# Graph and mixer layers on one core: the mixer output of a node tile placed one or two edge groups later, with doubled buffers

## What was changed

The output matmuls move from group b + 6 to b + 7, or to b + 8 where another tile has its bound sum at b + 7, since both use the same part of the bank. The divided rows `rr` and the bound row `ff` have two buffers, taken by turns. The last tile starts at group 89 (91 before), and the others are spread anew between group 11 and it, so that most start up to two groups earlier. The output offsets come to 8, 8, 8, 7 and so on by turns; the last tile's output is at group 96 (97 before). The squares `osq` keep a single buffer, and ScalarE's wait before it overwrites them follows the output to its new place.

```diff
-SECOND0, SECOND1 = FACTORS + 4, GR - 7
+SECOND0, SECOND1 = FACTORS + 4, GR - 9
 SECOND = [SECOND0 + o * (SECOND1 - SECOND0) // (T - 1) for o in range(T)]
...
-MIXED = [b + 6 for b in SECOND]
+MIXED = [b + 7 + (b + 7 in TOTAL) for b in SECOND]
...
-            KD * TD, KQ * P, 4 * D, KD * D, KD * D, 2 * D, D, KQ, 6 * KQ, 20 * P, 2 * P, 2 * KQ * P, P, 4 * P, 4 * P, 4 * P, 3 * P,
+            KD * TD, KQ * P, 4 * D, KD * D, KD * D, 2 * D, D, KQ, 6 * KQ, 20 * P, 2 * P, 2 * KQ * P, P, 4 * P, 4 * P, 8 * P, 3 * P,
...
-        ks, sq, oo, osq, rr, ff = (v3(a, P) for a in (ks_, sq_, oo_, osq_, rr_, ff_))
+        ks, sq, oo, osq, ff = (v3(a, P) for a in (ks_, sq_, oo_, osq_, ff_))
+        rr = rr_.rearrange("p (s j n) -> p s j n", s=2, j=4)
...
             def mixer_eps(o):
                 act.wait_ge(S("mix_f"), o + 1)
-                nc.scalar.activation(ff[:, 2, :], ff[:, 0, :], ACT.Sqrt, scale=1e-30).then_inc(S("mix_eps"), 1)
+                nc.scalar.activation(ff[:, 2, :], ff[:, o % 2, :], ACT.Sqrt, scale=1e-30).then_inc(S("mix_eps"), 1)
 
             def mixer_length(o):
                 act.wait_ge(S("mix_o"), o + 1)
                 if o > 0:
                     act.wait_ge(S("sum"), MIXED[o - 1] + 1)
-                nc.scalar.activation(osq_, rr_, ACT.Square).then_inc(S("mix_osq"), 1)
+                nc.scalar.activation(osq, rr[:, o % 2, :, :], ACT.Square).then_inc(S("mix_osq"), 1)
...
             def mixer_out(o, bank):
                 pe.wait_ge(S("mix_o"), o + 1)
                 for j in range(4):
-                    nc.tensor.matmul(mixed_rows(bank), rr[:, j, :], wres[:, j, :], start=j == 0, stop=j == 3)
-                nc.tensor.matmul(mixed_scalars(bank)[:, 1:2], ff[:, 0, :], ident[:, 0:1], start=True, stop=True)
+                    nc.tensor.matmul(mixed_rows(bank), rr[:, o % 2, j, :], wres[:, j, :], start=j == 0, stop=j == 3)
+                nc.tensor.matmul(mixed_scalars(bank)[:, 1:2], ff[:, o % 2, :], ident[:, 0:1], start=True, stop=True)
...
             def mixer_bound(o, bank):
-                nc.vector.tensor_scalar(ff[:, 0, :], bank[:, 3 * P:4 * P], 1.0 / A2, 1.0, ALU.mult, ALU.max)\
+                nc.vector.tensor_scalar(ff[:, o % 2, :], bank[:, 3 * P:4 * P], 1.0 / A2, 1.0, ALU.mult, ALU.max)\
                     .then_inc(S("mix_f"), 1)
...
             def mixer_divide(o):
-                at = hh[:, o % 2, :, :]
+                at, r = hh[:, o % 2, :, :], rr[:, o % 2, :, :]
                 v.wait_ge(S("mix_eps"), o + 1)
-                ch(nc.vector.tensor_tensor(rr, at[:, 6:10, :], ff[:, 2:3, :].to_broadcast((P, 4, P)), ALU.add))
-                ch(nc.vector.reciprocal(rr, rr))
+                ch(nc.vector.tensor_tensor(r, at[:, 6:10, :], ff[:, 2:3, :].to_broadcast((P, 4, P)), ALU.add))
+                ch(nc.vector.reciprocal(r, r))
                 v.wait_ge(S("mix_r"), o + 1)
-                ch(nc.vector.tensor_tensor(rr, rr, oo, ALU.mult))
-                nc.vector.tensor_tensor(rr, rr, PS[:, 4, :].rearrange("p (j n) -> p j n", n=P), ALU.mult)\
+                ch(nc.vector.tensor_tensor(r, r, oo, ALU.mult))
+                nc.vector.tensor_tensor(r, r, PS[:, 4, :].rearrange("p (j n) -> p j n", n=P), ALU.mult)\
                     .then_inc(S("mix_o"), 1)
```

## The program it belongs to

```python
# graph step
messages = edge_val[:, None] * embeddings[edge_src]
neighbor_emb = jax.ops.segment_sum(messages, edge_dst, num_segments=embeddings.shape[0])
interaction_emb = neighbor_emb * embeddings
side_emb = (neighbor_emb + interaction_emb) @ W2.T + b2
out = leaky_relu(embeddings @ W1.T + b1 + side_emb); out / max(norm(out), 1e-12)
# mixer step
h = relu(batchnorm(conv1d(logmap0(proj(x)), w_qkv)))
t = logmap0(proj(expmap0(h)))
s = conv1d(conv1d(t, w_dw), w_pw)
t2 = logmap0(proj(expmap0(concat(t, s))))
q, k, v = relu(q of t2), relu(k of t2), v of t2       # per head of 32
vk = jnp.einsum('ngdl,ngel->ngde', v, k)
out = jnp.einsum('ngde,ngdl->ngdl', vk, q)
out = out / (jnp.sum(v, -1, keepdims=True) + ATT_EPS)
ft = conv1d(logmap0(proj(expmap0(out))), w_res) + b_res
fx = proj(expmap0(ft))
# layer 0
x = x + graph(xn) + mixer(xn)
```

## Baseline

| | |
|---|---|
| time, median of 3 runs | 1916.45 us (1908.52 to 1917.47) |
| profiled execution, its own time | 1920.97 us |
| its span | 1919.2 us |
| mean granted clock of TensorE | 0.858 |
| TensorE (PE) busy | 1559.3 us, 81% of the span |
| TensorE weight loads (PEld) busy | 1431.9 us, 75% |
| VectorE (DVE) busy | 975.5 us, 51% |
| ScalarE (ACT) busy | 634.8 us, 33% |
| GpSimd (POOL) busy | 996.1 us, 52% |
| DMA, mean over the span | 88 GB/s |

### Profiler output for the unedited kernel

How to read it: one execution, slowest core, us unless ns; L and a number is a source line. 1 busy time by engine, 2 the same in 40 slices (tenths; PEclk the granted TensorE clock), 3 DMA queues, 4 the chain that set the end, 5 groups by cost and what they waited for, 6 DMA issues and landing times. The chain is left out here.

```text
span 1919.2 us, 29521 instructions
## 1 busy us (share of the span) xinstructions
PE 1559.3 (81%) x10110; PEld 1431.9 (75%) x10110; DVE 975.5 (51%) x2903; ACT 634.8 (33%) x1810; POOL 996.1 (52%) x970
## 2 busy tenths in 40 slices
PE   2998898888788771999759999989999737999960
PEld 1898887878778771777648988988889726999960
DVE  8226667676676755223355666432332165333437
ACT  2334454454445432343351220221212101333322
POOL 4557665665556531600027566777777434555423
PEclk9989888898888865999966776989999758999985
DMA  6223222222222211000043222343434292222233
GB/s 211 81 72 95 86 84 69 84 83 71 78 67 83 75 44 55 1 0 0 0 154 104 84 83 80 116 121 105 119 106 120 67 347 63 69 70 70 70 119 124
DMA packets 87206, 169.36 MB, mean 88 GB/s; under 512 B 20303, under 2 KB 49274, under 8 KB 87069
## 3 DMA queue, kind: packets, MB, share of 16 engines
q0 software_dynamic: 43776, 119.60, 21.4%
q1 hardware_dynamic: 42945, 47.39, 7.4%
q10 hardware_dynamic: 348, 0.60, 0.1%
HBM read 145.82 MB, written 21.70 MB: 87 GB/s over the span
## 5 line engine op out<-in xcount | busy, mean ns | idle before, releaser
L435 POOL DMA_INDIRECT work<-xs_table,tables x392 | 381.4, 973 | 333.2 <-issue 299.5
L435 POOL DMA_INDIRECT work<-xn_table,tables x392 | 400.2, 1021 | 284.6 <-PE PS L452 153.3
L448 PE MATMUL PS<-work 128*128 128x80 f32 x3136 | 445.6, 304 | 36.0 <-DVE work L1928 17.4
L448 PEld LDWEIGHTS PS<-work 128*128 128x128 f32 x3136 | 434.4, 220 | 45.2 <-issue 20.0
L461 DVE TENSOR_TENSOR big<-big,PS 128x240 f32 (+1 forms) x196 | 71.1, 363 | 295.6 <-PE PS L448 186.5
L897 ACT ACTIVATE work<-work,tables 128x80 f32<-128x80 bf16 x392 | 109.1, 351 | 225.7 <-DVE work L1761 225.6
L1058 ACT ACTIVATE work<-PS,work 128x128 f32<-128x128 f32 x200 | 56.4, 372 | 220.8 <-PE PS L1377 220.7
L1103 ACT ACTIVATE work<-PS,f0r 128x128 f32<-128x128 f32 x256 | 73.2, 369 | 155.2 <-PE PS L1477 155.2
L1477 PEld LDWEIGHTS PS<-tables,work 128*128 128x128 f32 x1024 | 121.0, 194 | 2.7 <-issue 1.1
L1477 PE MATMUL PS<-tables,work 128*128 128x128 f32 x1024 | 121.3, 277 | 0.7 <-DVE work L2150 0.7
L1489 PE MATMUL PS<-work 128*128 x512 | 119.4, 379 | 0.0
(11 more groups left out here) (424 smaller groups left out, 2658.4 us busy)
## 6 DMA issues: line engine op xcount, KB each, us to landing
big<-in_f_w SPq DMA_DIRECT2D x1, 8192.0 KB, 25.5
work<-in_f_w SPq DMA_DIRECT2D x1, 8192.0 KB, 34.7
work<-expert_rows SPq DMA_DIRECT2D x5, 1280.0 KB, 11.8
work<-xn_table,tables POOLq DMA_INDIRECT x392
work<-xs_table,tables POOLq DMA_INDIRECT x392
xn_table<-MB SPq DMA_DIRECT2D x5, 640.0 KB, 3.3
xs_table<-MB SPq DMA_DIRECT2D x5, 640.0 KB, 3.3
token_rows<-MB SPq DMA_DIRECT2D x5, 640.0 KB, 3.8
```

What stands on the lines that cost most here:

```text
L435: nc.gpsimd.indirect_dma_start(out=gath[:, g % B, j, :], out_offset=None, in_=dram, in_offset=bass.IndirectOffsetOnAxis(ap=idx[:, GR - 1 - ...
L448: ins = nc.tensor.matmul(PS[:, 5 + g % 2, k * W:(k + 1) * W], gath[:, g % B, j, k * P:(k + 1) * P], oh[:, g % RINGS[layer], j, :], start=j ...
```

## On the chip

Faster: a run takes 4.9% less time than it did.

The changed kernel takes 1819.45 us (1816.23 to 1819.96), against 1912.49 us for the kernel before, run beside it. The ratio is 0.9511, with a 95% interval of 0.9476 to 0.9546: 93 us, or 4.9%, faster. The profiled execution has a span of 1814.4 us (1919.2 before) at a mean granted clock of 0.879 (0.858 before). In the new program every line behind the set-up of the buffers has a number one higher, so L1241 is the former L1240, the output matmuls, and L1245 the former L1244, the sums of the squares. The two profiled executions lie 105 us apart, 12 us more than the medians: the one of the kernel before took 8 us more than its median, the one after 3 us less. So a size read from the two traces can be some microseconds off.

The account below looks back on a forecast made before the run. TensorE was taken to set the pace, busy 463 of 555 us between 160 and 715 us; 555 - 82.8 - 25 + 30 = 477 us, 78 us less. Predicted 1838 us, 8 times in 10 between 1808 and 1876 us.

Parts of the forecast that it names:

- The two waits in front of the output go: Mixer output: TensorE's waits for the divide's last multiply (44.1 us) and ScalarE's squares (38.7 us) both vanish, 82.8 us.
- Some of it comes back as TensorE waiting for VectorE: Same stretch: VectorE's slack shrinks to some 40 us; TensorE waits for its sums, one-hot windows or node inputs, 30 us.
- The clock comes back: TensorE, 160 to 715 us: granted clock returns from 0.86 to 0.91, same matmuls take 438 instead of 463 us, 25 less.
- The way to a loss: VectorE's divide sets the pace, waits move to the next gather, ScalarE delays the windows: 1925 us; slower 0.02.
- The tail: After the last group: the last tile's earlier start changes it little, since the steps there stay.

## Review

### Why the prediction was right, and where a size was off

**The cause.** TensorE runs its instructions in order. Two groups after the divide it reached the output matmuls of nearly every tile (22 waits for 25 tiles) before VectorE's last multiply, and then waited once more for ScalarE's squares, with the next gather queued behind. Placing the output one or two groups later puts gather matmuls that need nothing of the divide into this time. From 160 us to the last gather of the edge groups TensorE's idle time fell by 56 us, and its busy time, at a higher clock, by 42 us. With everything of the change kept but that place, the kernel took 1923.7 us; with it, 1819.4 us. With the place moved for 12 of the 25 tiles it took 1867.7 us, 45 of the 93 us. The second buffers only make the later place possible, and the earlier starts bring nothing by themselves: buffers and starts together, with the output at its old place, came out 11 us slower than the kernel before.

**The two waits in front of the output go (82.8 us foretold).** Right. They stood at 44.1 and 38.7 us and are 2.6 and 0.4 us now.

**Some of it comes back as TensorE waiting for VectorE (30 us foretold).** Right in kind and nearly in size. All other idle time of TensorE between 160 us and the last gather was 9.4 us and is 32.8 us now, 23 us more. Of the 32.8 us VectorE released 23.3 us, against 4.5 us of the 9.4 us before. The places foretold were the gather sums, the one-hot windows and the node inputs; the largest new wait is at another one, the bound matmul that waits for the sum of squares (13.1 us over 9 waits).

**The clock comes back (25 us foretold).** The mechanism was right and this term too small: with the same number of matmuls TensorE's busy time fell by 42 us, from 468.4 to 426.4 us. The forecast took 0.91, the clock from 100 to 160 us, ahead of the stalls, for the level to which the clock would return. It reached 0.93 overall and 0.97 up to 400 us (start and end, length, busy time of PE, PEld, DVE, ACT and POOL with the number of instructions, granted clock, DMA share, GB/s):

```profile
160.00:400.00 240.00, 223.84 (x1820) 215.37 (x1819) 203.23 (x503) 133.76 (x402) 183.98 (x178) 0.97 0.35 98
400.00:622.27 222.27, 202.60 (x1518) 193.65 (x1516) 180.38 (x461) 123.08 (x379) 145.90 (x141) 0.89 0.30 85
```

The sum of the measured terms for that stretch is -79.8 + 23.5 - 42.0 = -98.3 us, where -78 us was foretold. The rest of the program has unchanged work; in the two profiled executions it still differs by 6.5 us, so that they lie 105 us apart, and the terms are known to some microseconds only. The median moved by 93 us, to 1819 us where 1838 us was predicted, inside the range of 1808 to 1876 us.

**How a stall costs the clock.** The timeline of the kernel before shows it in one piece (start us, us, engine, line, and in brackets the idle time and its releaser):

```profile
660.50 1.97 PE L1240 MATMUL PS<-work 128*128 128x256 f32 x8 [0.80 <-DVE work L1664]
662.30 0.28 PE L1241 MATMUL PS<-ident,work 128*128 128x1 f32 x2
666.19 1.87 PE L1244 MATMUL PS<-ones,work 128*128 128x1 f32 x8 [3.61 <-ACT work L935]
667.92 3.68 PE L448 MATMUL PS<-work 128*128 128x80 f32 x16
...
```

In brackets L1664 is VectorE's last multiply and L935 ScalarE's squares. After 0.80 and 3.61 us of idle time the next gather (L448) of 16 matmuls takes 3.68 us. The same gather takes 1.91 us where no such wait stands before it, as here in the changed kernel:

```profile
439.86 1.50 PE L1218 MATMUL PS<-work 128*128 128x128 f32 x12
441.20 0.39 PE L1236 MATMUL PS<-work,ones 128*128 128x128 f32 x2
441.43 1.91 PE L449 MATMUL PS<-work 128*128 128x80 f32 x16
```

That is the lower and the upper of the two levels, 1.2 and 2.4 GHz. The Trainium skill, "TensorE: Matmul & The Clock Gate", section "HAM oscillation — how this bites in real kernels", describes a kernel whose every tile has a wait and then starts slow again; this trace agrees for the tile above, with 3.68 against 1.91 us. That the stalls cost the clock, and are not merely beside it, shows in the place undone: with buffers and starts kept and the output back at its old place, the two waits measured 83.5 us again and the clock of the stretch was 0.84 instead of 0.93. Filling the waits says the same, less strictly: the kernel before with useless matmuls in them, whose product nobody reads (71 us of busy time more), ran at a clock of 0.95 in that stretch and took 1888 us, 24 us less than without them. But the same filler raised the clock of the changed kernel too, from 0.93 to 0.99, where there was little stall left to fill; how much of its effect is its own wasn't separated.

**The way to a loss did not occur.** It was that the divide on VectorE sets the real pace, and that ScalarE, held until the later output is done, delays the windows. VectorE is busy for 384 of 462 us, still less than TensorE (426 us). TensorE waited 0.4 us for the squares and 2.1 us for ScalarE's weighed windows. The same useless matmuls put into the changed kernel added 66 us of busy time and made it 38 us slower; idle time took up only 8 us of them, and the kernel's own matmuls took 18 us less at the higher clock. Had TensorE mostly waited for VectorE, more of the 66 us would have gone into idle time.

**The tail.** Foretold as little changed by the last tile's earlier start: 2.8 us less from the last gather to the first matmul behind the edge groups.

### What to carry to other kernels

Look for waits in front of an in-order engine's cheap, late consumer, and place the consumer behind work that is ready anyway; the price is one more buffer for what it reads. When such a wait is on TensorE, count it twice: as idle time, and as the clock it costs the matmuls that follow. Here idle time fell by 56 us and busy time by 42 us. Then check what the second busiest engine has left, since part of the gain comes back as waits on it: 23 of 80 us here, 19 of them as waits for VectorE.

### What the runs showed of the hardware that was not expected

- Useless matmuls in TensorE's stalls made a kernel faster: 71 us of busy time added, 24 us less time (1888 against 1912.6 us).
- Without long stalls the clock was still not full. TensorE was busy for 92% of the stretch (426 of 462 us) at 0.93. With the useless matmuls in front of the output and of the sums of the squares, the kernel's own ran at 0.99 and took 18 us less, while idle time fell by only 7.8 us. Which property of the added matmuls brought this wasn't tested.
- A single wait was enough for a slow stretch in the changed kernel, too: after one of 2.57 us the next gather (L449) took 3.54 us, where it takes 1.91 us at full clock.

```profile
450.87 2.05 PE L1258 MATMUL PS<-work,big 128*128 128x256 f32 x4 [2.57 <-issue]
452.71 1.91 PE L1260 MATMUL PS<-work 128*128 128x256 f32 x4
454.42 3.54 PE L449 MATMUL PS<-work 128*128 128x80 f32 x16
```
